# Moving DMA issues between queues, and a normalization from VectorE to ScalarE, in a layer of attention and quantized feed-forward

**Profile.** The page is one execution under the profiler, slowest core; times in us unless marked ns, Lnnn a source line. Parts: engine busy times, 40 slices in busy tenths (PEclk is TensorE's granted clock), DMA queues, the critical chain, the costliest instruction groups (busy, mean ns, idle before and its releaser), DMA issues.

```text
span 5338.7 us, 37264 instructions; the slowest of 8 cores (5323.9 to 5338.7 us)
## 1 busy us (share of the span) xinstructions
PE 2299.6 (43%) x10182; PEld 1016.9 (19%) x10182; DVE 3116.8 (58%) x3457; ACT 2127.1 (40%) x2306; POOL 69.5 (1%) x133
## 2 busy tenths in 40 slices
PE   1443413443100024444444444444444405888888
PEld 0111101111000011111211211211112102444443
DVE  3777657777312337777777787777777731111111
ACT  1222213333234546555556555565555521111111
POOL 1000000000000000000000000000000000000000
PEclk9666656666555566777767767767777657888888
DMA  4222203332123320000000000000000032222221
GB/s 87 78 77 68 76 0 104 107 105 88 67 92 106 113 82 10 20 20 20 20 20 10 20 20 20 20 10 20 20 20 20 16 79 95 79 89 89 85 89 52
DMA packets 84687, 296.02 MB, mean 55 GB/s; under 512 B 9728, under 2 KB 9728, under 8 KB 76288
## 3 DMA queue, kind: packets, MB, share of 16 engines
q1 hardware_dynamic: 32256, 134.23, 7.3%
q10 hardware_dynamic: 36864, 113.26, 6.5%
q0 software_dynamic: 15360, 46.15, 3.2%
HBM read 209.72 MB, written 92.27 MB: 57 GB/s over the span
## 4 chain that ended last, share of the span: by engine, by line
DVE 35%; PE 27%; ACT 19%; issue 10%; DMA 8%; DVEq 1%; ACTq 1%; POOL 0%; POOLq 0%; SPq 0%
ACT rA L695 10%; DVE fl L698 10%; PE PB L636 6%; DVE lh L377 6%; PE PC L639 5%; PE PC L836 4%; PE PA L836 4%; DVE lh L374 3%; PE PB L822 3%; DVE stat L657 3%; DMA wf<-wdT 2%; PE PT L806 2%; DMA wdT_sb<-swdT 2%; ACT z_hqT L810 2%; DVE fl L704 2%
## 5 line engine op out<-in xcount | busy, mean ns | idle before, releaser
L636 PE MATMUL PB<-wgT_sb,f_xiT 128*128 128x512 bf16 x2048 | 863.7, 422 | 1277.3 <-ACT f_g L645 1162.8
L695 ACT ACTIVATE rA<-fl,cbias 128x1024 bf16<-128x1024 f32 x512 | 587.9, 1148 | 440.6 <-DVE fl L685 283.7
L698 DVE SCALAR_TENSOR_TENSOR fl<-rA,fl 128x1024 f32<-128x1024 bf16 x512 | 627.2, 1225 | 164.2 <-ACT rA L695 163.6
L704 DVE SCALAR_TENSOR_TENSOR fl<-rB,fl 128x1024 f32<-128x1024 bf16 x512 | 624.6, 1220 | 11.9 <-ACT rB L701 8.1
L701 ACT ACTIVATE rB<-fl,cbias 128x1024 bf16<-128x1024 f32 x512 | 586.8, 1146 | 14.2 <-DVE fl L704 12.3
L636 PEld LDWEIGHTS PB<-wgT_sb,f_xiT 128*128 128x128 bf16 x2048 | 218.1, 106 | 1598.7 <-issue 1410.5
L639 PE MATMUL PC<-wuT_sb,f_xiT 128*128 128x512 bf16 x1024 | 469.0, 458 | 0.0
L639 PE MATMUL PA<-wuT_sb,f_xiT 128*128 128x512 bf16 x1024 | 389.0, 380 | 0.0
L645 ACT ACTIVATE f_g<-PB,cgv 128x512 f32<-128x512 f32 x256 | 167.9, 680 | 544.1 <-PE PC L639 519.2
L377 DVE TENSOR_TENSOR lh<-lh,lh 128x1024 f32<-128x1024 f32 x256 | 313.7, 1225 | 27.7 <-DVE lh L374 1.4
L492 PE MATMUL P<-p_w,p_rep 128*128 128x512 bf16 x64 | 37.5, 585 | 660.2 <-DVE p_w L489 630.0
(11 more groups left out here) (132 smaller groups left out, 3358.9 us busy)
## 6 DMA issues: line engine op xcount, KB each, us to landing
shqT<-f_hq SPq DMA_DIRECT2D x32, 1024.0 KB, 4.4
z_hq<-shqT SPq DMA_DIRECT2D x32, 1024.0 KB, 5.4
wf<-wgT ACTq DMA_DIRECT2D x48, 512.0 KB, 3.6
wf<-wuT ACTq DMA_DIRECT2D x48, 512.0 KB, 3.7
wf<-wdT ACTq DMA_DIRECT2D x48, 512.0 KB, 3.6
xbuf<-x SPq DMA_DIRECT2D x32, 512.0 KB, 4.9
sacc<-accs SPq DMA_DIRECT2D x32, 512.0 KB, 2.8
z_acc<-sacc ACTq DMA_DIRECT2D x32, 512.0 KB, 6.3
```

Source lines behind the costliest of these rows:

```text
L636: last = te.matmul(gps, lhsT, wgT_sb[:, k * I + jj * 512:k * I + (jj + 1) * 512], start=(k == 0), stop=(k == 7))
L695: o("scalar", (lambda j=j, scale=scale: lambda s: s.activation(rA[:], fl1[:], AF.Relu, scale=scale, bias=cbias[:, j:j + 1]))(), reads=[fl1 ...
L698: o("vector", (lambda cc=cc, op1=op1: lambda v: v.scalar_tensor_tensor(fl1[:], rA[:], cc, fl1[:], ALU.min, op1))(), reads=[rA_b], writes=[ ...
L704: o("vector", (lambda cc=cc, op1=op1: lambda v: v.scalar_tensor_tensor(fl2[:], rB[:], cc, fl2[:], ALU.min, op1))(), reads=[rB_b], writes=[ ...
```

**Timings so far.**

| | us |
|---|---|
| time before, median of 2 runs (5339.99 to 5370.98) | 5355.49 |
| the profiled execution | 5340.35 |
| its span | 5338.7 |
| first batch, projection steps and global key (read off the windows) | to about 840 |
| second batch, projection steps | to about 1390 |
| weight quantization, first to last issue of a load | 1390.9 to 1957.6 |

**Reference program.**

```python
xn = _layernorm(x, axis=-1)                      # x: (16, 2048, 1024) fp32
x = x + attn(xn, Wq, Wk, Wv, Wr) + ffn(xn, w_gate, w_up, w_down)

def attn(x, Wq, Wk, Wv, Wr):                     # all W (1024, 1024)
    query, key_, value = x @ Wq, x @ Wk, x @ Wv
    alpha = jax.nn.softmax(query * SCALE, axis=-1)
    global_query = jnp.sum(query * alpha, axis=1)
    p = global_query[:, None, :] * key_
    beta = jax.nn.softmax(p * SCALE, axis=-1)
    global_key = jnp.sum(p * beta, axis=1)
    return query + (global_key[:, None, :] * value) @ Wr

def _weight_quant(w):                            # to -1, 0, 1 times the mean |w|
    scale = 1.0 / jnp.clip(jnp.mean(jnp.abs(w)), 1e-05)
    return jnp.clip(jnp.round(w * scale), -1.0, 1.0) / scale
def _act_quant(x):                               # by row, to 8-bit integers
    scale = 127.0 / jnp.clip(jnp.max(jnp.abs(x), axis=-1, keepdims=True), 1e-05)
    return jnp.clip(jnp.round(x * scale), -128.0, 127.0) / scale
def ffn(x, w_gate, w_up, w_down):                # inner size 4096
    gate = jax.nn.silu(_bitlinear(x, w_gate))    # _bitlinear: both quantized
    return _bitlinear(gate * _bitlinear(x, w_up), w_down)
```

**Modification.** The loads of the absolute-sum tiles alternate between ScalarE's and GpSimd's queue. The normalized tile is made on ScalarE as scale*x + bias, with a small VectorE operation for the bias. The store of the int tile goes from GpSimd to ScalarE, that of V from ScalarE to GpSimd, that of the accumulator is split over SyncE and GpSimd, and the loads of the weight quantization go round over SyncE, ScalarE and GpSimd.

```diff
--- before.py
+++ after.py
@@ -292,8 +292,9 @@
             w_hh = wgT_h if nm == "wg" else wuT_h
             src = w_hh[(k // 4) * 128:(k // 4 + 1) * 128, (k % 4) * D:(k % 4 + 1) * D]
         col = {"wg": 0, "wu": 32, "wd": 64}[nm] + k
-        o("scalar", (lambda src=src, slot=slot:
-                     lambda s: s.dma_start(out=wf32[slot], in_=src))(),
+        o("scalar" if idx % 2 == 0 else "gpsimd",
+          (lambda src=src, slot=slot:
+           lambda s: s.dma_start(out=wf32[slot], in_=src))(),
           writes=[wf32_bl[slot]], dma=True)
         o("scalar", (lambda slot=slot, col=col:
                      lambda s: s.activation(wabs[:], wf32[slot], AF.Abs,
@@ -345,9 +346,13 @@
         xnf = xnf_s[t % 2]
         xnf_b = xnf_sbl[t % 2]
         xi16_, xi16_b_ = (xi16, xi16_b) if t % 2 == 0 else (xi16b_t, xi16b_bl)
-        o("vector", (lambda xb=xb, ss=ss, xnf=xnf: lambda v: v.tensor_scalar(
-            xnf[:], xb, stat[:, ss + 1:ss + 2], stat[:, ss + 5:ss + 6],
-            ALU.subtract, ALU.mult))(),
+        o("vector", (lambda ss=ss: lambda v: v.scalar_tensor_tensor(
+            stat[:, ss + 6:ss + 7], stat[:, ss + 1:ss + 2], -1.0,
+            stat[:, ss + 5:ss + 6], ALU.mult, ALU.mult))(),
+          reads=[sb_], writes=[sb_])
+        o("scalar", (lambda xb=xb, ss=ss, xnf=xnf: lambda s: s.activation(
+            xnf[:], xb, AF.Identity, scale=stat[:, ss + 5:ss + 6],
+            bias=stat[:, ss + 6:ss + 7]))(),
           reads=[xbb, sb_], writes=[xnf_b])
         o("vector", (lambda ss=ss, xnf=xnf: lambda v: v.reduce_max(
             stat[:, ss + 7:ss + 8], xnf[:], axis=AX.X, apply_absolute_value=True))(),
@@ -382,7 +387,7 @@
         o("vector", (lambda xi16_=xi16_: lambda v: v.tensor_tensor(
             xi16_[:], lh2[:], lh1[:], ALU.subtract))(),
           reads=[lh2_b, lh1_b], writes=[xi16_b_])
-        o("gpsimd", (lambda t=t, xi16_=xi16_: lambda g: g.dma_start(
+        o("scalar", (lambda t=t, xi16_=xi16_: lambda g: g.dma_start(
             out=sxi_h[t * TP:(t + 1) * TP, :], in_=xi16_[:]))(),
           reads=[xi16_b_], writes=[sxi_b[t]], dma=True)
 
@@ -423,7 +428,7 @@
         v16_, v16_b_ = (v16, v16_b) if t % 2 == 0 else (v16b_t, v16b_bl)
         o("scalar", (lambda v16_=v16_: lambda s: s.copy(v16_[:], PC[:]))(),
           reads=PC_bl, writes=[v16_b_])
-        o("scalar", (lambda t=t, v16_=v16_: lambda s: s.dma_start(
+        o("gpsimd", (lambda t=t, v16_=v16_: lambda s: s.dma_start(
             out=sV_h[t * TP:(t + 1) * TP, :], in_=v16_[:]))(),
           reads=[v16_b_], writes=[sV_b[t]], dma=True)
         o("vector", (lambda ss=ss: lambda v: v.reduce_max(
@@ -450,7 +455,10 @@
             accs_[:], xbuf[xslot], PA[:], ALU.add))(),
           reads=[xbuf_bl[xslot]] + PA_bl, writes=[accs_b_])
         o("sync", (lambda t=t, accs_=accs_: lambda s: s.dma_start(
-            out=sacc_h[t * TP:(t + 1) * TP, :], in_=accs_[:]))(),
+            out=sacc_h[t * TP:(t + 1) * TP, 0:512], in_=accs_[:, 0:512]))(),
+          reads=[accs_b_], writes=[sacc_b[t]], dma=True)
+        o("gpsimd", (lambda t=t, accs_=accs_: lambda s: s.dma_start(
+            out=sacc_h[t * TP:(t + 1) * TP, 512:D], in_=accs_[:, 512:D]))(),
           reads=[accs_b_], writes=[sacc_b[t]], dma=True)
         for h in range(2):
             o("tensor", (lambda h=h: lambda te: te.matmul(
@@ -532,7 +540,7 @@
             tgt = wgT_sb if nm == "wg" else wuT_sb
             tgt_b = wgT_sb_b if nm == "wg" else wuT_sb_b
             oap = tgt[:, (k // 4) * I + (k % 4) * D:(k // 4) * I + (k % 4 + 1) * D]
-        o("scalar" if idx % 2 == 0 else "gpsimd",
+        o(["sync", "scalar", "gpsimd"][idx % 3],
           (lambda src_=src_, slot=slot:
            lambda s: s.dma_start(out=wf32[slot], in_=src_))(),
           writes=[wf32_bl[slot]], dma=True)
```

**Effect.** Change in run time: +5.6%.

The changed kernel takes 5629.3 us (median), the kernel before 5340.1 us in the same session: a ratio of 1.0556, 95% interval 1.0509 to 1.0602. It is slower by about 290 us. The profiled execution's span is 5629.0 us against 5338.7 us. In some executions of most kernels here the cores of one die show a lower granted clock and the time is up to about 2% longer; ratios with an interval take in part of these, while the times in us leave them out.

A forecast was written before the change was run, and what follows sets the result against it. The projection stage was taken as set by VectorE's in-order chain, about 35 us a step. The terms 94 + 170 + 19 - 93 = +190 us led to a forecast of 5,545 us, range 5,450 to 5,640.

The forecast's parts named there:

- The main cause: Projection stage: int-tile store in ScalarE's queue holds absolute sums, casts and exponential until VectorE's chain ends; 94 + 170 us.
- The size of a step's stall: Projection steps: about 5.9 us with two sums, 11.3 with four; sixteen first-batch steps 94 us, fifteen second-batch 170.
- steady load: Absolute sums in the projection stage: one whose load ScalarE issues takes 2.5 us of wait and 1.25 of work.
- The early loads from GpSimd: Absolute sums in the projection stage: one loaded early from GpSimd takes 1.25 us, against about 3.7 with ScalarE's load.
- The normalization on ScalarE: Normalized tile: 0.81 us replaced by small VectorE operation, handover and about 1.1 us on ScalarE; 0.6 a tile, 19 us.
- The weight quantization: After the projections: a third of loads from SyncE saves 2.5 us a w_down tile, 0.2 each other; 80 + 13 = 93 us.
- The outcome in which it would not get slower: Projection stage: store delays ScalarE only past its casts, some 2 us a step, about 5,320 us; 9% within 2%, 4% faster.

**Why the prediction was right in its mechanism, and where its terms were off.**

The forecast was +190 us to 5,545, range 5,450 to 5,640; measured were 5,629 and +290. Direction and cause held, and the size was a third too small: every term that was off was off to the same side. That the range held is partly luck. The 190 us were added to 5355, the median of two executions, while ten gave 5340; from there the same sum and margins would end at 5,625, below the 5,629.

**The main cause, held.** The forecast said that the store of the int tile, placed in ScalarE's list ahead of the absolute sums, would make sums, casts and exponential wait for VectorE's rounding chain. That is what costs the time. Put on SyncE, with everything else of the change kept, the store cost nothing any more: 5304 to 5306 us instead of 5629. Put on ScalarE in the kernel before, with nothing else changed, it made 5766 us out of 5339. In the changed kernel VectorE's wait for the exponential is 363.9 us against 57.5.

**The size of a step's stall, too small.** The forecast priced it at 5.9 us with two sums and 11.3 us with four (its own terms add up to 5.8 and 10.7), and counted 16 and 15 such steps; there are 15 and 14. Of the 363.9 us, 140.2 are in the first batch and 223.7 in the second. Above the 28.8 a batch of the kernel before (57.5/2) this is 7.4 us a step (111/15) and 13.9 (195/14). Two things were mis-sized. The first load of a step was given the 2.5 us of wait of a steady load, which is issued about 1.1 us before the sum ahead of it ends. Here nothing runs ahead of it: from VectorE's last write to the start of the sum, with the issue of the store and the whole load between them, it took 4.7 us (1213.28 to 1217.95; 4.1 to 5.0 in all 29 steps). And a load issued early from GpSimd was taken as free, while in a step of four sums only the first of the two is: the second needs the buffer that the second sum frees. It was issued at 1220.91 us, 0.6 us after that sum, and the last sum waited 1.60 us for it.

**The first steps of each batch, left out.** The forecast counted only steps with a softmax in them. In the others the squares of the next tile stand behind the sums, and VectorE's wait for them grew by 90 us: 76 ahead of the second tile of the first batch, 14 in the second batch. Only the 14 go with the store, for with the store on SyncE the 76 stayed; they belong to the next paragraph. The wait for the first projections became 68 us shorter in return. With this the store and the sums' loads cost 328 us where 264 were forecast.

**The early loads from GpSimd, no gain by themselves.** With the store out of the way they shorten nothing, since the sums run while ScalarE would idle anyway. At the start they cost: the first stood behind 24 weight loads in GpSimd's list, was issued at 106.1 us, and the second tile's squares stood behind its sum on ScalarE. With the store on SyncE and the sums' loads back on ScalarE the kernel took 5294 us instead of about 5305.

**The normalization on ScalarE, right.** Forecast +19 us; alone it measured +24 us (interval 15 to 38). The ScalarE operation takes 1.24 us, not 1.1. Work was taken off the busiest engine of the stage, and the stage got longer, because that engine had nothing else to do until the result came back: it saved 21 us of work and waited 45 us more.

**The weight quantization, too hopeful.** Forecast -93 us, measured -66 us in the changed kernel and -64 in the kernel with the round-robin loads alone (5270 us, 5335 before). A w_down tile became 2.0 us shorter (8.5 to 6.6), not 2.5; a w_up tile gained 0.15, and w_gate nothing, where 0.2 was forecast for both.

The Trainium skill, in "DMA: Bandwidth & Descriptors" under "Issuing engines are not separate DMA queues", says that transfers issued by different engines share the same DMA engines, so that spreading them saves only the time to issue them. By the landing times the trace agrees that no transfer got faster: wf tiles landed 3.6 to 3.7 us after their issue before, 4.0 to 4.5 after. But the 66 us won and the 328 lost are both more than issue time (0.33 to 0.54 us a DMA). The loss comes from what a DMA stands behind in its issuer's list. So, by all that the traces show, does the gain: it is in the w_down tiles, where loads stood behind stores (one was issued at 1509.03 us, behind a store at 1508.62 that had waited for VectorE), and next to nothing where there are no stores.

**The outcome in which it would not get slower.** It was that the store holds ScalarE up only past its casts, some 2 us a step. The sums found no idle time: the stall was 7.4 and 13.9 us. Its 5,320 us do not come out of its terms either, which give 62 + 19 - 93 = -12 us, about 5,343.

**The terms together.** +328 for the store with the loads around it, +24 for the normalization, -66 for the quantization: +286 of the 290 us.

**What to carry to other kernels.**

A store of a late result belongs in the list of an engine that has nothing urgent to do behind it. Before moving a DMA to another engine's list, look at what that list holds after it, and whether anything on the critical path comes from there, be it work or only a load: here ScalarE's list was a wrong place (5629 us), and GpSimd's, where the kernel before has the store without harm, became one once it also issued loads that ScalarE needs (5618 us). SyncE's, with input loads two tiles ahead, was right (5305 us).

Taking an operation off a busy in-order engine pays only if that engine has other work to do while it waits for the result; otherwise compare the handover and the other engine's duration with what is saved.

**What the runs showed that was not expected.**

A DMA that an idle engine issues only when a late result is there costs its whole time, and not the wait of a steady load. In all 29 steps with a softmax behind the store, the first sum of the changed kernel started 3.6 to 4.6 us after the issue of its load (median 4.2), and 4.1 to 5.0 us after VectorE's last write. In the kernel before, that time is 3.65 us for loads in the middle of a step, but only 2.5 us of it are ScalarE's wait. With only the store moved the first sum started 3.6 to 5.7 us after the issue (median 4.1). Why single steps differ by up to 2 us was not looked into.

The kernel with the store alone moved took 137 us more than the full change. The normalization and the round-robin loads alone are worth +24 and -64 us, so the rest of the change takes back some 97 us here, though it gains nothing without the stall. VectorE's wait for the exponential fits: 363.9 us in the full change, 462.3 with the store alone. Once the sums stand on the critical path, the early loads from GpSimd shorten them (13.2 instead of 15.9 us from the store to the K cast, with four sums). A kernel with only the store and these loads moved was not run, so this share is read off the traces and not isolated.
